# A cross-attention kernel that keeps all context tiles of a batch, pipelines its last step, and places a pair's mix behind the next pair's scores

### Which function is being tuned?

```python
x = x + xattn(layernorm(x), ctx)       # x: 16 x 64 x 512, ctx: 16 x 1601 x 512
...
q = (xq @ Wq.T).reshape(B, SQ, 16, 32)
kv = (xkv @ Wkv.T).reshape(B, SKV, 2, 16, 32)
k, v = kv[:, :, 0], kv[:, :, 1]
att = softmax(einsum('bxhd,byhd->bhxy', q, k) * 32 ** -0.5)
x = einsum('bhxy,byhd->bxhd', att, v).reshape(B, SQ, 512)
return x @ Wout.T + bout
...
x = x + attn(layernorm(x), ...)        # scan of 2x2 matrices
x = x + ffn(layernorm(x), ...)         # eight experts, capacity 160
```

### What was edited?

The turned context has room for all 13 tiles of a batch, and each is turned once. The turns of the next batch are spread over the periods as `TURNS` says, and the ring of loaded tiles has four places. Scores are cut by chunk, three banks of 384 columns and one of 449, and the turned probabilities of a bank are those of that chunk; the bank of chunk 3 is evicted in two instructions, as its last tile is short. Keys lie in 16 slots of one chunk and one pair, and a slot is written again when its pair's scores are done. `mix` of a pair stands behind `scores` of the next in TensorE's order. In the last step the probabilities are turned into the three projection banks, and the scores of the next pair are made bank by bank between the turns of this one.

```diff
-RING = 3
+RING = 4
 G = 4
 PAIRS = H // 2
-SBANKS = 4
-ET_LAST = 512 - P
-SB = (SKV + 1 - ET_LAST) // (SBANKS - 1)
-S_AT = [(SBANKS - 1 - j) * SB for j in range(SBANKS)]
-SBN = [SKV - S_AT[0]] + [SB] * (SBANKS - 1)
-SKVE = SKV + 1
-
-QUADS = [[NTILE - 1]] + [list(range(q, q + 4)) for q in range(NTILE - 5, -1, -4)]
-NQ = len(QUADS)
+SBANKS = len(CHUNKS)
+S_AT = [chunk[0] * P for chunk in CHUNKS]
+SBN = [sum(TOKENS[i] for i in chunk) for chunk in CHUNKS]
+KEYS = max(n + n % 2 for n in SBN)
...
-CT_TILES = 10
+LATE = ALL_PAIRS - PERIODS
+TURNS = [[0, 2, 2, 2], [3, 2, 2, 0]]
+FIRST_TURNS = [3, 3, 4, 0]
 FIRST = len(CHUNKS[0])
 
-PE_STEPS = [("scores", 0), ("turn", 0), ("keys", 0), ("probs", 0), ("turn", 1), ("keys", 1), ("probs", 1), ("probs", 2), ("turn", 2),
-            ("values", 0), ("probs", 3), ("turn", 3), ("values", 1), ("mix", 0)]
-ACT_STEPS = [("products", 0), ("turn", 0), ("exp", 0), ("exp", 1), ("exp", 2), ("exp", 3), ("keys", 0), ("high", 0), ("turn", 1),
+PE_STEPS = [("scores", 0), ("mix", 0), ("turn", 0), ("keys", 0), ("probs", 0), ("turn", 1), ("keys", 1), ("probs", 1), ("probs", 2), ("turn", 2),
+            ("values", 0), ("probs", 3), ("turn", 3), ("values", 1)]
+ACT_STEPS = [("turn", 0), ("exp", 0), ("products", 0), ("exp", 1), ("exp", 2), ("keys", 0), ("turn", 1), ("exp", 3), ("high", 0),
              ("keys", 1), ("high", 1), ("high", 2), ("turn", 2), ("values", 0), ("high", 3), ("turn", 3), ("values", 1)]
-DVE_STEPS = [("max", 1), ("max", 0), ("max", 2), ("max", 3), ("turn", 0), ("keys", 0), ("low", 0), ("turn", 1), ("keys", 1),
+DVE_STEPS = [("max", 0), ("max", 1), ("max", 2), ("max", 3), ("turn", 0), ("keys", 0), ("turn", 1), ("low", 0), ("keys", 1),
              ("low", 1), ("low", 2), ("turn", 2), ("values", 0), ("low", 3), ("turn", 3), ("values", 1)]
-S_ORDER = [1, 0, 2, 3]
...
+TURNED = [(0, t) for t in range(FIRST)]
+TURNED_IN = {}
 for _s in range(STEPS):
     for _i in range(PERIODS):
+        _n = 0 if _s >= 2 * B - 1 else TURNS[(_s + 1) % 2][_i] if _s else FIRST_TURNS[_i]
+        TURNED_IN[_s, _i] = range(len(TURNED), len(TURNED) + _n)
+        TURNED += [divmod(len(TURNED) + x, NTILE) for x in range(_n)]
...
+KEY_SLOTS, _free = {}, list(range(PERIODS * SBANKS))
+for _s in range(2 * B):
+    for _i in range(PERIODS):
+        if _s:
+            _free += [KEY_SLOTS[_s - 1, _i, _c] for _c in range(SBANKS)]
+        for _q in range(PERIODS):
+            KEY_SLOTS[_s, _q, _i] = _free.pop(0)
...
-        cT_hi = sb("cT_hi", [P, DC, CT_TILES * P], F32R)
-        cT_lo = sb("cT_lo", [P, DC, CT_TILES * P], F32R)
-        k2 = sb("k2", [P, PAIRS, SKVE], F32R)
+        cT_hi = sb("cT_hi", [P, DC, NTILE * P], F32R)
+        cT_lo = sb("cT_lo", [P, DC, NTILE * P], F32R)
+        k2 = sb("k2", [P, PERIODS * SBANKS, KEYS], F32R)
...
+        def probs_bank(gp, u):
+
+            return s_ps[:, u, :] if gp < LATE else proj[((gp - LATE) * SBANKS + u) % BANKS][:, :]
...
+            def score(gp, j):
+
+                n = width(j)
+                k = k2[:, KEY_SLOTS[gp // PERIODS, gp % PERIODS, j], 0:n]
+                pe.matmul(s_ps[:, j, 0:n], qb_hi[:, gp % 2, :], k, start=True, stop=False)
+                pe.matmul(s_ps[:, j, 0:n], qb_lo[:, gp % 2, :], k, start=False, stop=True).then_inc(s_done, 1)
+
             def scores(gp):
 
                 p = gp % PAIRS
                 pe.wait_ge(qb_done, 8 * gp + 8)
                 if p % PERIODS == 0:
                     pe.wait_ge(low_done, before("keys", gp // PERIODS, PERIODS - 1, 1) + 1)
-                for j in S_ORDER:
+                for j in range(SBANKS):
                     if gp:
-                        pe.wait_ge(e_lo_done, (gp - 1) * NQ + j + 1)
-                    n = SBN[j] + SBN[j] % 2
-                    k = k2[:, p, S_AT[j]:S_AT[j] + n]
-                    pe.matmul(s_ps[:, j, 0:n], qb_hi[:, gp % 2, :], k, start=True, stop=False)
-                    pe.matmul(s_ps[:, j, 0:n], qb_lo[:, gp % 2, :], k, start=False, stop=True).then_inc(s_done, 1)
+                        pe.wait_ge(e_lo_done, (gp - 1) * SBANKS + j + 1)
+                    score(gp, j)
 
             def turn_probs(gp, u):
 
                 pe.wait_ge(exp_done, gp * SBANKS + u + 1)
-                for k, i in enumerate(QUADS[u]):
+                if gp >= LATE:
+                    n = (gp - LATE) * SBANKS + u
+                    if n < BANKS:
+                        pe.wait_ge(low_done, len(USES))
+                    else:
+                        pe.wait_ge(e_lo_done, LATE * SBANKS + n - BANKS + 1)
+                for k, i in enumerate(CHUNKS[u]):
                     n = TOKENS[i]
-                    mm = pe.transpose(s_ps[0:n, u, k * P:(k + 1) * P], e[:, i * P:i * P + n], ident[:, :])
+                    mm = pe.transpose(probs_bank(gp, u)[0:n, k * P:(k + 1) * P], e[:, i * P:i * P + n], ident[:, :])
                 mm.then_inc(et_done, 1)
...
-                        elif what == "mix" and gp >= 0:
-                            mix(gp)
+                        elif what == "mix" and gp >= 1:
+                            mix(gp - 1)
+            scores(LATE)
+            mix(LATE - 1)
+            for gp in range(LATE, ALL_PAIRS):
+                for u in range(SBANKS):
+                    turn_probs(gp, u)
+                    if gp + 1 < ALL_PAIRS:
+                        if u == 0:
+                            pe.wait_ge(qb_done, 8 * gp + 16)
+                        score(gp + 1, u)
+                mix(gp)
...
+        def prob_parts(u):
+
+            tiles = CHUNKS[u]
+            whole = [(0, n) for n in [sum(TOKENS[t] == P for t in tiles)] if n]
+            return whole + [(k, 1) for k, t in enumerate(tiles) if TOKENS[t] < P]
...
+            for gp in range(LATE, ALL_PAIRS):
+                exp(gp, 0)
+                exp(gp, 1)
+                products(gp - 1)
+                high(gp, 0)
+                exp(gp, 2)
+                high(gp, 1)
+                exp(gp, 3)
+                high(gp, 2)
+                high(gp, 3)
             products(ALL_PAIRS - 1)
...
+            for j in range(SBANKS):
+                maxima(LATE, j)
+            for gp in range(LATE, ALL_PAIRS):
+                for u in range(SBANKS):
+                    low(gp, u)
+                    if gp + 1 < ALL_PAIRS:
+                        maxima(gp + 1, u)
+            denominators(B - 1)
```

More of the change, by code:

```diff
@@ L75 @@
-TURNED = [(0, t) for t in CHUNKS[0]]
-TURNED_IN, PLACES, LAST_TURNED = {}, [place_of(0, 0) + x for x in range(FIRST)], {(0, 0): FIRST - 1}
+TURNED = [(0, t) for t in range(FIRST)]
+TURNED_IN = {}
 for _s in range(STEPS):
     for _i in range(PERIODS):
[L79 to L88, removed]
+        _n = 0 if _s >= 2 * B - 1 else TURNS[(_s + 1) % 2][_i] if _s else FIRST_TURNS[_i]
+        TURNED_IN[_s, _i] = range(len(TURNED), len(TURNED) + _n)
+        TURNED += [divmod(len(TURNED) + x, NTILE) for x in range(_n)]
@@ L343, in width @@
             return n + n % 2
-        def tokens(c):
-            return slice(CHUNKS[c][0] * P, CHUNKS[c][0] * P + width(c))
+        def probs_bank(gp, u):
+            return s_ps[:, u, :] if gp < LATE else proj[((gp - LATE) * SBANKS + u) % BANKS][:, :]
         def before(kind, *key):
@@ L412, in queries @@
                     pool.tensor_tensor(qb_lo[to], q[rows, n % 2, k, :], qb_hi[to].bitcast(F32), ALU.subtract).then_inc(qb_done, 1)
-            pool.memset(cT_hi[:, :, CT_TILES * P - P + TOKENS[-1]:CT_TILES * P - P + TOKENS[-1] + 1].bitcast(F32), 0.0).then_inc(zeroed, 1)
-            pool.memset(cT_lo[:, :, CT_TILES * P - P + TOKENS[-1]:CT_TILES * P - P + TOKENS[-1] + 1].bitcast(F32), 0.0).then_inc(zeroed, 1)
+            pool.memset(cT_hi[:, :, NTILE * P - P + TOKENS[-1]:NTILE * P - P + TOKENS[-1] + 1].bitcast(F32), 0.0).then_inc(zeroed, 1)
+            pool.memset(cT_lo[:, :, NTILE * P - P + TOKENS[-1]:NTILE * P - P + TOKENS[-1] + 1].bitcast(F32), 0.0).then_inc(zeroed, 1)
             pool.memset(qb_hi[:, :, :].bitcast(F32), 0.0).then_inc(zeroed, 1)
@@ L460, in keys @@
             def keys(s, i, k):
-                c, at = chunk_of(s, i), place_of(s, i)
                 out = bank_of(before("keys", s, i, k))
-                pe.wait_ge(low_done, before("turn", last_turned(s, i)) + 1)
-                g = 2 * (s % 2) + k
+                pe.wait_ge(low_done, before("turn", s // 2 * NTILE + CHUNKS[i][-1]) + 1)
+                g, at = 2 * (s % 2) + k, CHUNKS[i][0] * P
                 for d in range(DC):
-                    w, m = (slice(None), d, slice(g * P, (g + 1) * P)), (slice(None), d, slice(at * P, at * P + width(c)))
-                    mm = split3(out[:, 0:width(c)], wkv_hi[w], wkv_lo[w], cT_hi[m], cT_lo[m], d == 0, d == DC - 1)
+                    w, m = (slice(None), d, slice(g * P, (g + 1) * P)), (slice(None), d, slice(at, at + width(i)))
+                    mm = split3(out[:, 0:width(i)], wkv_hi[w], wkv_lo[w], cT_hi[m], cT_lo[m], d == 0, d == DC - 1)
                 mm.then_inc(filled, 1)
```

(55 more changed lines are left out.)

### Where does the old version spend its time?

How to read it: one execution, slowest core, us unless ns; L and a number is a source line. 1 busy time by engine, 2 the same in 40 slices (tenths; PEclk the granted TensorE clock), 3 DMA queues, 4 the chain that set the end, 5 groups by cost and what they waited for, 6 DMA issues and landing times. The chain is left out here.

```text
span 2447.8 us, 41661 instructions
## 1 busy us (share of the span) xinstructions
PE 2298.5 (94%) x16316; PEld 2205.8 (90%) x16316; DVE 1330.9 (54%) x2575; ACT 1209.7 (49%) x3078; POOL 545.0 (22%) x1417
## 2 busy tenths in 40 slices
PE   7999999999999999999999999999999584599995
PEld 6999999999999999999999999999999453499995
DVE  5566666565666666666666666656565368300002
ACT  2465656566655566556655565656665331111110
POOL 1022222222222222222222222222222256200001
PEclk9999999999999999999999999999999787799998
DMA  5111111121111111111111111112110350367773
GB/s 202 46 42 35 44 33 53 25 57 28 49 33 44 38 45 44 35 42 40 46 40 42 36 45 33 53 25 57 29 48 8 93 165 0 127 231 254 255 249 105
DMA packets 103826, 176.10 MB, mean 72 GB/s; under 512 B 15680, under 2 KB 26432, under 8 KB 103504
## 3 DMA queue, kind: packets, MB, share of 16 engines
q1 hardware_dynamic: 97488, 162.42, 21.1%
q0 software_dynamic: 6144, 11.02, 2.2%
HBM read 157.60 MB, written 15.79 MB: 71 GB/s over the span
## 5 line engine op out<-in xcount | busy, mean ns | idle before, releaser
L648 DVE TENSOR_TENSOR k<-proj,k 64x384 fp32r<-64x384 f32 (+1 forms) x512 | 293.0, 572 | 388.9 <-ACT k L587 381.6
L456 PE MATMUL proj<-wkv_hi,cT_hi 128*128 128x256 f32 (+1 forms) x1664 | 492.3, 296 | 8.3
L458 PE MATMUL proj<-wkv_hi,cT_lo 128*128 128x256 f32 (+1 forms) x1664 | 469.9, 282 | 0.0
L457 PE MATMUL proj<-wkv_lo,cT_hi 128*128 128x256 f32 (+1 forms) x1664 | 469.8, 282 | 0.0
L456 PE MATMUL proj<-cT_hi,wkv_hi 128*128 128x384 f32 (+1 forms) x1024 | 368.7, 360 | 0.1
L600 ACT ACTIVATE e<-s_ps,neg_max 128x406 f32<-128x406 f32 (+1 forms) x512 | 297.3, 594 | 116.4 <-DVE neg_max L662 108.0
L458 PE MATMUL proj<-cT_hi,wkv_lo 128*128 128x384 f32 (+1 forms) x1024 | 352.6, 344 | 0.0
L457 PE MATMUL proj<-cT_lo,wkv_hi 128*128 128x384 f32 (+1 forms) x1024 | 352.0, 344 | 0.0
L432 POOL TENSOR_TENSOR o<-av 128x64 f32<-128x64 f32 x128 | 41.1, 321 | 1363.8 <-PE s_ps L494 1316.2
L456 PEld LDWEIGHTS proj<-wkv_hi,cT_hi 128*128 128x128 f32 (+1 forms) x1664 | 310.5, 187 | 26.8 <-DVE cT_lo L643 26.8
L659 DVE TENSOR_REDUCE mx<-s_ps 128x1 f32<-128x406 f32 (+1 forms) x512 | 258.4, 567 | 113.5 <-PE s_ps L494 113.5
(11 more groups left out here) (176 smaller groups left out, 3568.6 us busy)
## 6 DMA issues: line engine op xcount, KB each, us to landing
w<-in_L_ffn_W_dram SPq DMA_DIRECT2D x64, 1024.0 KB, 7.6
ring<-in_ctx_dram SPq DMA_DIRECT2D x240, 256.0 KB
q<-q_dram POOLq DMA_DIRECT2D x128, 32.0 KB, 2.7
o_dram<-o SPq DMA_DIRECT2D x64, 64.0 KB, 1.7
ob<-o_dram SPq DMA_DIRECT2D x16, 256.0 KB, 3.2
disp<-zeros SPq DMA_DIRECT2D x1, 2560.0 KB, 16.1
xin<-disp SPq DMA_DIRECT2D x8, 320.0 KB, 7.0
eout<-y POOLq DMA_DIRECT2D x8, 320.0 KB, 3.1
```

Of the source, the lines that this page charges most:

```text
L456: pe.matmul(out, w_hi, m_hi, start=first, stop=False)
L457: pe.matmul(out, w_hi, m_lo, start=False, stop=False)
L458: return pe.matmul(out, w_lo, m_hi, start=False, stop=last)
L648: ins = dve.tensor_tensor(keys_to(s, i, k, sub, 1), keys_out(s, i, k, sub), keys_to(s, i, k, sub, 0).bitcast(F32), ALU.subtract)
```

### How fast was the old version?

| what | before |
|---|---|
| median of three runs | 2447.89 us (2447.07 to 2448.88) |
| profiled execution, its own time | 2449.53 us |
| span of the profile | 2447.8 us |
| TensorE busy over the span | 2298.5 us (94%) |
| VectorE, ScalarE, GpSimd busy | 1330.9, 1209.7, 545.0 us |
| TensorE busy from 230 to 1000 us | 766.32 of 770 us, granted clock 1.00 |
| TensorE busy from 1000 to 1700 us | 696.74 of 700 us, granted clock 1.00 |
| TensorE busy from 1913 to 1930 us (last step) | 12.23 of 17 us, granted clock 0.90 |

### Did it help?

Change in run time: -1.7%.

The changed kernel takes 2405.62 us (2405.13 to 2408.32, four runs) against 2447.94 us for the kernel before on the same chip: 42.3 us less, a ratio of 0.9829 with a 95% interval of 0.9812 to 0.9846. The profiled execution has a span of 2403.8 us, 44.0 us less than before.

What follows compares the result with a forecast made beforehand. The prediction took the attention stage to be bound by the amount of TensorE work, with other engines' waits hidden. From 2447.9 us it took 28 for the turns and added 4 for the last step: 2424 us, range 2406 to 2439.

Steps and rivals of the forecast that it cites:

- What bounds the stage: Attention stage, 230 to 1700 us: TensorE busy 1463 of 1470 us, so its work bounds; waits of other engines are hidden.
- The gain from the turns: Context transposes while projecting: 48 turns of four transposes go, at 0.59 us each, 28 us saved, between 20 and 40.
- costly place: Turn between eight probability transposes and second values matmul: costs 0.81 us, estimated 0.4 after first keys; used once per batch, not five times.
- The mix behind the next scores: TensorE's order in the attention stage: moving the mix wins almost nothing, as there is hardly an idle gap to fill.
- The last step: Last pairs: TensorE waits for the next pair's queries; 9.9 us a pair against 8.85, about 4 us lost with start and end.
- The way to the other side: ScalarE turns tile 0 before the first exponential; TensorE waits 0.3 us in 128 periods, 38 us, giving 2462 us; slower 0.04.

### Why was the prediction right in direction and too small?

**The main cause.** The kernel became 42.3 us faster because two things left TensorE's path while it projects, and one came in at the end. The 48 turns that no longer run were worth 20.8 us: with chunk 0 turned a second time again the changed kernel took 2427.0 us and gained 21.56 us over the kernel before in place of 42.32. The other and larger part was a wait. The first values matmul of a period with a third turn stood about 0.35 us until VectorE had read the PSUM bank of the second turn. There are 80 such periods, 5 of 8, and the idle time at one weight load was 26.8 us before, 0.6 after. With nothing but the order of evictions changed, so that ScalarE and VectorE take the second turn earlier, the kernel before took 2419.7 us, 28.8 us less. The pipelined last step gave 8.2 us back: with it undone the changed kernel took 2397.6 us and gained 50.56 us. 20.8 + 28.8 - 8.2 = 41.4 of the 42.3 us measured. The 95% interval of each of these gains reaches some 4 us to either side, so the last microsecond cannot be placed.

**What bounds the stage: right in the large, wrong about the waits.** The prediction took TensorE as fully busy, since its matmuls covered 1463 of 1470 us, and concluded that waits for other engines were hidden and that hardly a gap was left. TensorE does set the pace here, but the waits that it took as hidden were worth 28.8 us, far more than those 7 us of idle time. Here the prediction failed most. Matmuls overlap, and the end of one covers part of a wait ahead of the next: where the weights of the values waited 0.35 us, the matmuls show a gap of 0.11. The weight loads show it better. They were busy for 747.30 of the 770 us from 230 to 1000 us before (the second busy time of the line below), and for 758.85 after:

```profile
230.00:1000.00 770.00, 766.32 (x5567) 747.30 (x5567) 480.88 (x927) 462.04 (x1181) 179.83 (x528) 1.00 0.15 41
```

The Trainium skill, "Perfetto Trace Analysis", section "Identifying the Most-Contended Engine", says that matmul busy time is a poor measure of how near TensorE is to its limit, because pipelined instructions look smaller in a trace, and names the share of peak arithmetic and the busy share of the weight loads in its place. This trace agrees on the measure: matmuls went from 99.5% to 100%, weight loads from 97.1% to 98.6%. It differs on the reason, as the overlap made the matmuls look fuller here, with a gap of 0.11 us where the weights waited 0.35.

**The gain from the turns: the term that was mis-sized.** The prediction set 48 turns at 0.59 us, the busy time of a turn, 28 us. A turn amid other matmuls costs 0.43 us, as its first and last matmuls overlap their neighbours in the trace: 20.8 us, 7 less than forecast. It also read 0.81 us for a turn behind the probabilities, called that a costly place, and saw that the change would use the place once per batch instead of five times; but it did not ask what the place cost, nor add it to the sum. With the second turn evicted earlier and nothing else changed, the same stretch with a turn in it took 1.42 us in place of 1.80, against 0.99 without a turn. So the 0.81 was a turn of 0.43 and 0.38 for the wait behind it, and that wait was the larger part of the gain: a term that the prediction put at nothing. The row that names it, with 26.8 us of idle time ahead of the values' weights, released by VectorE's low part of the context, stood on the page of the kernel before.

**Why that wait went.** Two parts of the change could each remove it: the second turn is evicted ahead of the fourth exponential and of the first probabilities, and only one period in eight still has a third turn. The first was shown alone, and sufficed. How much the second would give by itself was not run.

The Trainium skill, "Perfetto Trace Analysis", section "Optimization Strategy", says that a gap which keeps coming back on the engine that should be full can mean that SBUF or PSUM has no room for the next tile. The trace agrees that the gap was a wait for a bank, about 0.35 us in 68 places between 200 and 1800 us; here the order of evictions removed it with the same three banks.

**The mix behind the next scores: right that it wins little here, wrong that there was no gap.** With the mix put back, the rest of the change kept, the kernel took 2409.3 us, 39.3 us under the kernel before in place of 42.3, within the spread of these runs. Moved alone into the kernel before it gained 8.5 us: the idle time of that same bank wait fell from 26.8 to 20.0 us, which is most of it; where the other 1.7 us lie is not shown. More was expected of the move, but ScalarE's order puts the reading of the mix first, so that its first exponential moved back by 1.45 us along with the mix.

**The last step: right mechanism, half the size.** The prediction named it: the queries of the next pair start only when the previous mix has been read, and TensorE stands on them. It put a pair at 9.9 us and the loss at 4 us; a pair took 11.7 us and the loss was 8.2 us. The order of GpSimd is the cause: with the queries made one place earlier a pair took 6.7 us and the kernel 2390.5 us. Two things that the estimate had too small can be read. The eight operations of GpSimd took 3.0 us from the first to the last in place of 2.5, as there is time between them. And after TensorE had stood for 4.0 us the granted clock was 0.56 for the next 4.5 us (close to the 1.2 GHz level), and a score matmul took up to 0.69 us that takes 0.34 at the full clock. From a pair's first score to its mix it took 4.46 us so (1854.04 to 1858.50), and 3.68 us in the run with the earlier queries, without that wait (1856.32 to 1860.00). These are 0.5 and 0.8 of the 1.8 us that a pair was over the estimate; what made up the rest is not shown.

**The way to the other side did not come.** The prediction named a wait of TensorE for the exponentials, 0.3 us in each of 128 periods, since ScalarE takes a turn ahead of the first of them. In the changed kernel the weight loads of the turned probabilities stood idle for 12.6 us over the whole projecting stage, and only 1.1 us of that ended with an exponential:

```profile
L481 PEld LDWEIGHTS s_ps<-ident,e 128*128 128x128 f32 x1612 | 194.1, 140 | 12.6 <-ACT e L596 1.1
```

**The sum.** 28 - 4 = 24 us were predicted, about 50 - 8 = 42 came. The missing wait is larger than the whole miss: the turns were priced 7 us too high and the last step 4 us too low, both towards a larger gain, and that the forecast is no further off is luck to that extent. The time of 2405.62 us lies 0.4 us under the low end of the range, 2406.

### What carries over to other kernels?

Where the same operation costs twice as much in one place of a repeated stretch as in another, as 0.81 and 0.43 us here, the difference can be a wait. Look for its releaser in the idle time of the weight loads: here matmuls that overlap showed TensorE as 99.5% busy while it waited in 5 of 8 periods. Price work that leaves TensorE by the distance between the starts of its neighbours with and without it, not by its busy time. When a loop is pipelined, walk through the order of every engine that feeds it, small ones too: here one engine's place for eight small operations made the pipelined last step 8 us slower than the plain one, and with them one place earlier it was some 7 us faster.

### What was not expected of the hardware?

Four transposes of 128 columns, each 0.27 us long in the trace and 0.59 us together in busy time, lengthened a period by 0.42 to 0.43 us. In the last step the granted clock was 0.56 in the 4.5 us behind a wait of 4.0 us, and the matmuls that then ran took up to twice their time, so that the wait cost more than its own length; with the waits gone the granted clock of the last step was 0.95 in place of 0.81.
